# Relational graph layer on one core: ScalarE's row fetches handed to Pool, raw gathers paced by the table's groups

**Trace summary.** How to read it: one execution, slowest core, us unless ns; L and a number is a source line. 1 busy time by engine, 2 the same in 40 slices (tenths; PEclk the granted TensorE clock), 3 DMA queues, 4 the chain that set the end, 5 groups by cost and what they waited for, 6 DMA issues and landing times.

```text
span 2075.8 us, 36365 instructions
## 1 busy us (share of the span) xinstructions
PE 1544.0 (74%) x10568; PEld 1168.4 (56%) x10568; DVE 1311.6 (63%) x4142; ACT 342.6 (17%) x427; POOL 1554.0 (75%) x1646
## 2 busy tenths in 40 slices
PE   0027787877877878877878778788788777787787
PEld 0015565656655655665656556566666555566566
DVE  7755755756756666656666665665665766665654
ACT  5740201111111111110210210210111111111010
POOL 7777777777777777777777777777777777777775
PEclk9997988898898888888989898888888898888999
DMA  9964444444444444444444444444444444444443
GB/s 356 333 220 118 126 127 129 124 130 131 122 132 129 124 130 125 128 130 123 130 131 122 131 127 126 129 126 128 124 129 130 122 130 131 122 131 129 123 132 97
DMA packets 133927, 290.09 MB, mean 140 GB/s; under 512 B 34510, under 2 KB 77386, under 8 KB 130654
## 3 DMA queue, kind: packets, MB, share of 16 engines
q0 software_dynamic: 78624, 214.80, 35.9%
q10 hardware_dynamic: 49922, 54.25, 8.1%
q1 hardware_dynamic: 5180, 18.71, 2.6%
HBM read 262.02 MB, written 25.60 MB: 139 GB/s over the span
## 4 chain that ended last, share of the span: by engine, by line
POOL 56%; issue 19%; PE 13%; DMA 11%; DVE 1%; ACT 1%; DVEq 0%; POOLq 0%; SPq 0%; ACTq 0%
POOL rows L419 56%; PE psum L968 8%; DMA rows<-h_table,src_i 6%; DMA h_table<-room 4%; PE psum L1031 3%; PE psum L973 1%; DMA room<-x 1%; ACT psum L485 1%; DVE stats L623 0%; PE psum L961 0%; PE psum L1017 0%; DVE room L835 0%; DVE mv L630 0%; PE psum L939 0%; DVEq L822 0%
## 5 line engine op out<-in xcount | busy, mean ns | idle before, releaser
L419 POOL DMA_INDIRECT rows<-h_table,src_i x1542 | 1460.0, 947 | 472.6 <-issue 456.8
L835 DVE TENSOR_TENSOR room<-room,psum 128x256 f32 x1661 | 695.0, 418 | 645.6 <-PE psum L1031 522.4
L968 PE MATMUL psum<-w_sb,room 128*128 128x256 f32 x3104 | 1017.4, 447 | 4.2 <-DVE room L835 4.2
L1031 PE MATMUL psum<-onehot,rows 128*128 128x128 f16 x6260 | 671.2, 237 | 401.7 <-DMA rows<-h_table,src_i 399.3
L1031 PEld LDWEIGHTS psum<-onehot,rows 128*128 128x128 f16 x6260 | 465.2, 105 | 719.3 <-DMA rows<-h_table,src_i 566.3
L968 PEld LDWEIGHTS psum<-w_sb,room 128*128 128x128 f32 x3104 | 604.0, 222 | 55.3 <-issue 4.5
L760 DVE TENSOR_SCALAR onehot<-lane,base_i 128x128 f16<-128x128 f16 x1565 | 436.1, 280 | 65.2 <-DVE room L835 1.5
L508 ACT COPY room<-zeros 128x2048 f32<-128x2048 f32 x94 | 178.5, 1899 | 1497.7 <-DVE result L788 1393.6
L973 PE MATMUL psum<-w_sb,own_hT 128*128 128x256 f32 x384 | 119.8, 395 | 0.0
L408 POOL DMA_INDIRECT raw<-x,src_i x96 | 93.0, 969 | 31.2 <-issue 28.9
L1073 PE MATMUL psum<-unfit_p,ones 128*1 128x6 f32 x2 | 0.2, 168 | 114.7 <-DVE room L665 114.7
(11 more groups left out here) (68 smaller groups left out, 260.6 us busy)
## 6 DMA issues: line engine op xcount, KB each, us to landing
rows<-h_table ACTq DMA_DIRECT2D x2944, 1.0 KB
rows<-h_table,src_i POOLq DMA_INDIRECT x1542
own<-h_table ACTq DMA_DIRECT2D x97, 128.0 KB, 3.1
own_x<-x ACTq DMA_DIRECT2D x97, 128.0 KB, 3.3
out<-result ACTq DMA_DIRECT2D x97, 128.0 KB, 2.1
room<-x SPq DMA_DIRECT2D x12, 1024.0 KB, 7.8
h_table<-room ACTq DMA_DIRECT2D x12, 1024.0 KB, 7.5
w_sb<-weight SPq DMA_DIRECT2D x2, 1024.0 KB
```

Of the source, the lines that this page charges most:

```text
L419: nc.gpsimd.indirect_dma_start(out=rows[:, q % NB, :], out_offset=None, in_=table[:, :], in_offset=bass.IndirectOffsetOnAxis(ap=src_i[:, c ...
L835: nc.vector.tensor_tensor(window, window, sum_of(c).rearrange("p (a w) -> p a w", w=W), ALU.add).then_inc(added, 1)
L968: nc.tensor.matmul(bank[:, 0:D], nodes[:, m, :], w_sb[:, h, r, :], start=(m == 0), stop=False)
L1031: last = nc.tensor.matmul(sum_of(c)[:, h * P:(h + 1) * P], now[:, part * D + h * P:part * D + (h + 1) * P], onehot[:, k, :], start=(part = ...
```

**Timings so far.**

| | before |
|---|---|
| time, median of 3 runs (lowest to highest) | 2076.62 us (2076.61 to 2078.06) |
| the profiled execution: its time, its span | 2077.54 us, 2075.8 us |
| TensorE matmul busy | 1544.0 us (74%) |
| VectorE busy | 1311.6 us (63%) |
| ScalarE busy | 342.6 us (17%) |
| Pool busy | 1554.0 us (75%) |
| mean granted TensorE clock | 0.885 of full speed |

**Reference program.**

```python
h = jnp.maximum(_layernorm(x, axis=-1), 0.0)
hx = jnp.einsum('ni,rio->rno', h, weight)            # weight: 8 x 256 x 256
msg = hx[edge_type, src]                             # one message for each edge
agg = jax.ops.segment_sum(msg, dst, num_segments=N)  # summed at the destination
out = x + agg * 0.5 ** 0.5 + h_bias + (h @ loop_weight) * 0.5 ** 0.5
```

**Patch.** ScalarE fetches no rows: its list of sources, the two buffers, the preparation of the offsets and their semaphores are gone. Pool gathers all 1,565 chunks of the table, into 20 buffers. In the first stage Pool's raw gather number 18 + 7i waits until i + 1 of the table's groups are split. The one-hot matrices of the first 17 chunks still raise `onehot_ready`; later ones raise nothing, and TensorE has no wait on them.

```diff
-    NB = 18
-    AB = 2
+    NB = 20
...
-    SCALAR_K = 4
-    SCALAR_STEPS = range(7, STEPS - 1, 4)
...
+    FIRST_BEHIND, RAW_BEHIND = 18, 7
...
-        gathered = [c for c in range(E_CHUNKS) if not is_raw(c) and c not in listed]
+        gathered = [c for c in range(E_CHUNKS) if not is_raw(c)]
...
+        raw_behind = {FIRST_BEHIND + RAW_BEHIND * i: i + 1 for i in range(LN_GROUPS - 1)
+                      if FIRST_BEHIND + RAW_BEHIND * i < RAW}
...
+                if r in raw_behind:
+                    pool.wait_ge(s_split, raw_behind[r])
                 nc.gpsimd.indirect_dma_start(
                     out=raw[:, r, :], out_offset=None, in_=x[:, :],
...
-                    if t < len(SCALAR_ROWS) * len(scalar_chunks):
-                        fetch_rows(t)
...
             def make_onehot(c):
                 if is_raw(c):
-                    nc.vector.tensor_scalar(raw_onehot[:, :], lane[:, :], slot[:, c:c + 1], None, ALU.is_equal
-                                            ).then_inc(raw_onehot_ready, 1)
+                    made = nc.vector.tensor_scalar(raw_onehot[:, :], lane[:, :], slot[:, c:c + 1], None, ALU.is_equal)
                 else:
...
+                if c < K:
+                    made.then_inc(onehot_ready, 1)
...
-                split_sources()
-                list_offsets()
...
-                        if after % K == a and after < E_CHUNKS:
-                            pe.wait_ge(onehot_ready, table_chunks_before(min(after - a + b, E_CHUNKS)))
+                        if after == a:
+                            pe.wait_ge(onehot_ready, b)
...
-                        pe.wait_ge(raw_onehot_ready, s + 1)
...
-                turn_sources()
-                pe.wait_ge(onehot_ready, table_chunks_before(ONEHOT_GROUPS[0][1]))
+                pe.wait_ge(s_split, LN_GROUPS + 1)
+                pe.wait_ge(onehot_ready, ONEHOT_GROUPS[0][1])
```

More of the change, by code:

```diff
@@ L48, in relational_graph_layer @@
     FIRST_SOURCES = 512
-    SCALAR_K = 4
-    SCALAR_STEPS = range(7, STEPS - 1, 4)
-    SCALAR_ROWS = [(0, 32), (32, 64), (64, 96), (96, 128)]
-    ROW_BYTES = 4 * D
+    FIRST_BEHIND, RAW_BEHIND = 18, 7
     ONEHOT_GROUPS = [(0, 6), (6, 12), (12, 17)]
@@ L74, in relational_graph_layer @@
     table = nc.dram_tensor("h_table", (N, 2 * D), fp16, kind="Internal").ap()
[L76 to L81, removed]
     ctx = ExitStack()
@@ L114, in relational_graph_layer @@
         index_now = sb("index_now", [P, 1], i32)
[L115 to L118, removed]
+        rows = sb("rows", [P, NB, 2 * D], fp16)
         onehot = sb("onehot", [P, K, P], fp16)
@@ L195, in relational_graph_layer @@
         s_raw = [sem(f"raw_rows_landed{g}") for g in range(RAW_GROUPS)]
-        raw_onehot_ready = sem("raw_onehot_ready")
         s_key_room = sem("general_room_free")
@@ L227, in relational_graph_layer @@
         landed = [sem(f"rows_landed{b}") for b in range(NB)]
[L228 to L231, removed]
         onehot_ready = sem("onehot_ready")
@@ L277, in is_raw @@
             return c % K == K - 1 and c // K < RAW
-        gathered = [c for c in range(E_CHUNKS) if not is_raw(c) and c not in listed]
+        gathered = [c for c in range(E_CHUNKS) if not is_raw(c)]
         gather_of = {c: q for q, c in enumerate(gathered)}
-        def table_chunks_before(c):
-            return c - min(c // K, RAW)
+        raw_behind = {FIRST_BEHIND + RAW_BEHIND * i: i + 1 for i in range(LN_GROUPS - 1)
+                      if FIRST_BEHIND + RAW_BEHIND * i < RAW}
         def ring_slot(t):
@@ L528, in store_tile @@
                 act.dma_start(out[a:a + P - p, :], result[p:P, t % 2, :]).then_inc(stored[t % 2], 16)
[L530 to L541, removed]
             def copy_hT(t, to=own_hT):
@@ L578, in _ @@
                 scale_raw(0)
-                act.wait_ge(list_ready, 1)
                 for t in range(TILES - 2):
@@ L756, in make_onehot @@
                 if is_raw(c):
-                    nc.vector.tensor_scalar(raw_onehot[:, :], lane[:, :], slot[:, c:c + 1], None, ALU.is_equal
-                                            ).then_inc(raw_onehot_ready, 1)
-                else:
-                    nc.vector.tensor_scalar(onehot[:, c % K, :], lane[:, :], slot[:, c:c + 1], None, ALU.is_equal
-                                            ).then_inc(onehot_ready, 1)
+                    made = nc.vector.tensor_scalar(raw_onehot[:, :], lane[:, :], slot[:, c:c + 1], None, ALU.is_equal)
+                else:
+                    made = nc.vector.tensor_scalar(onehot[:, c % K, :], lane[:, :], slot[:, c:c + 1], None, ALU.is_equal)
+                if c < K:
+                    made.then_inc(onehot_ready, 1)
             def raw_statistics(g, k):
@@ L874, in general_chunk @@
                 dve.sem_inc(g_target, 1)
[L876 to L895, removed]
             dve.wait_ge(s_flag, 1)
@@ L945, in own_rows @@
                 pe.wait_ge(own_landed[t % 2], 16 * (t // 2 + 1))
-                if t == 0:
-                    pe.wait_ge(list_ready, 1)
                 turn_rows(t % 2)
@@ L985, in tile_product @@
                 product(products[t % 2], m, ring[:, :, ring_slot(t):ring_slot(t) + P], t + 1, own_hT if t < TILES - 2 else last_hT[0])
[L987 to L993, removed]
             def gates_of_next(c, i):
@@ L1019, in tensor_step @@
                     else:
[L1020 to L1027, removed]
+                        q = gather_of[c]
+                        pe.wait_ge(landed[q % NB], 16 * (q // NB + 1))
+                        now = rows[:, q % NB, :]
                         for i in range(2 * H):
```

**Outcome.** Run time went up by 1.3%.

| | before | after |
|---|---|---|
| time, median of 6 runs (lowest to highest) | 2076.78 us (2076.47 to 2078.06) | 2103.32 us (2102.0 to 2105.02) |
| ratio, 95% interval | | 1.0127, 1.0114 to 1.014 |
| the profiled execution: its time, its span | 2077.54, 2075.8 us | 2104.82, 2103.0 us |
| Pool busy; number of table gathers | 1554.0 us, 1,542 | 1575.7 us, 1,565 |
| TensorE matmul busy | 1544.0 us | 1569.9 us |

A forecast was written before the change was run, and what follows sets the result against it. Pool's gathers, one every 1.252 us, were taken to bound the kernel from the end of the first stage almost to the end. Sum: 2076.6 + 28.8 (23 more gathers) - 0.4 = 2105.0 us, range 2101 to 2108.

The forecast's parts named there:

- Pool bounds the kernel, one gather each 1.252 us, and the new ones come at the same pitch: From the first stage's end almost to the run's end, Pool's gather pitch of 1.252 us sets the time; 23 more follow it.
- Two more buffers buy nothing: At Pool's table gathers: only 52 gaps put down to TensorE, 0.3 us each, so Pool never truly waits for a buffer.
- ScalarE's fetches lay beside the path: During the table gathers: ScalarE's fetches do not slow Pool, 160 gathers in 200 us with them, 40 in 50 us without.
- the strongest way to the other side: Pool's table gathers: without ScalarE's fetches each starts 0.02 us sooner, 31 us in all, about 2074 us; chance of faster 0.02.
- The new waits of the raw gathers hold Pool little: First stage: seven gathers last 8.8 us, about a group's turn, so the waits hold Pool little, 1 us either way.
- All 23 gathers on the path, 28.8 us, and 0.4 us given back at the end: Pool's path to the end: 23 x 1.252 = +28.8 us, less 0.4 us, giving 2105.0 us.
- the 1 us allowed for the first stage: First stage, where raw gathers get new waits: an allowance of 1 us either way for Pool being held.
- The 0.4 us given back: The 18 us tail after Pool's last gather: less hurried TensorE may give back up to 1 us; 0.4 us in the sum.

**Why the prediction was right.**

The main cause of the slowdown is that Pool must issue 23 more indirect gathers, of which 22 count, and Pool's issue is what bounds the kernel from the end of the first stage to chunk 1617 of 1661. There the chain of waits, followed back from the last instruction, has Pool in it for the last time. Each gather takes 0.947 us of Pool and a gap of 0.3 us. With these gathers left out of the changed kernel (the messages of their edges are then missing) the time went from 2103.3 back to 2075.35 us, 0.9998 of the kernel before (0.9988 to 1.0007).

- **Pool bounds the kernel, one gather each 1.252 us, and the new ones come at the same pitch.** Right. The pitch, from the start of one gather to the start of the next, was 1.2517 us before and 1.2513 us after. With 45 of the changed kernel's gathers left out the time fell by 55.2 us, 1.255 us for each of the 44 ahead of the point where the chain leaves Pool.
- **What the profile counts as Pool's busy time.** It is the issue and not the transfer: a gather keeps Pool busy for 0.947 us, and its rows have landed 2.8 us (median) after its start. The Trainium skill, "Perfetto Trace Analysis", section "DMA Instruction — SWDGE (GPSIMD)", says that the profiler's end of such an instruction is where the descriptors have been generated, not where the data have moved. The trace agrees, with 0.947 us against 2.8 us. With a new gather each 1.25 us, the transfers overlap, while on Pool the gathers come one behind the other.
- **Two more buffers buy nothing.** Right as far as the traces show: the longest gap of a gather put down to TensorE was 0.3 us before and after, the ordinary gap, so no wait for a buffer made a gather late. A run with the number of buffers alone changed was not made.
- **ScalarE's fetches lay beside the path.** Right, but the count that it was read from was too coarse to show it. I compared 160 gathers in 200 us, with fetches, with 40 in 50 us, without. One gather in 40 is 0.03 us of pitch, more than the 0.02 us a gather by which, on the strongest way to the other side, the fetches would slow Pool. The later traces settle it: the pitch was 1.2517 us with the fetches and 1.2508 to 1.2513 us in the changed kernel and four variants of it, which have none, at most 0.0009 us less, or 1.4 us over the walk. Without the fetches and without the 23 gathers the kernel took 2075.35 us, against 2075.65 us for the kernel before on the same chip. The Trainium skill, "DMA: Bandwidth & Descriptors", section "SWDGE vs HWDGE vs iDMA", says that descriptors for DMAs issued from ScalarE are made in hardware and those of GpSimd's DMAs by software on its cores. The traces agree as far as the pitch goes: it was the same within 0.0009 us with and without ScalarE's fetches.
- **The new waits of the raw gathers hold Pool little.** Right. But for the first, which waited 2.2 us for the list of sources as before (2.3 us), no raw gather had a gap above 0.3 us. With only the 23 gathers handed to Pool (and 20 buffers), without these waits and with all raises of the one-hot matrices kept, the kernel took 2103.2 us against 2103.3 us for the whole change.
- **All 23 gathers on the path, 28.8 us, and 0.4 us given back at the end.** This step missed by one gather: 28.4 us net were forecast and 26.5 us measured (27.2 us between the two profiled executions, whose parts follow). I took the work that is TensorE's and VectorE's own to begin at Pool's last gather, 18 us before the end. It begins when the rows of chunk 1617 land. The gather of this chunk starts 69.5 us before the end, with 41 gathers still to be issued. So gathers behind that chunk cost nothing, and one of the 23 was among them. With 20 of the last 43 gathers left out, Pool started its last one 25.8 us sooner and the kernel took 2104.12 us, no less than with them. The right term is 22 x 1.2517 = 27.5 us. The rest of the 27.2 us is +0.9 us at the first table gather, within the 1 us allowed for the first stage and of open cause, -0.6 us from the start of chunk 1617's gather to the end (69.5 to 68.9 us), and about -0.6 us from the slightly shorter pitch (0.0004 us x 1,500). The 0.4 us given back was a guess within the 1 us allowed, and not worked out.

What gives each gather its gap of 0.3 us was not looked into.

**What to carry to other kernels.**

When one engine issues the same instruction at a fixed pitch nearly all the time and never waits for a buffer, the price of a change is the number of such instructions times the pitch, and work that another engine with time to spare did in its place is a real saving. Count only those instructions that come before the point where the chain of waits leaves the engine for the last time; the engine's last instruction is not that point. The share of busy time (75%) understates such a limit, since the gap before each instruction belongs to it. A count of instructions in a short stretch does not show a small change of the pitch; the first and last start over the whole walk do.

**What the runs showed of the hardware.**

- Pool's pitch for an indirect gather of 128 rows of 1 KB was nearly the same in all six kernels. With 2,944 DMAs of ScalarE beside it, it was 1.2517 us, and in the five kernels without them 1.2508 to 1.2513 us, averaged from the first start to the last.
- A gather kept Pool busy for 0.947 us, and its rows had landed 2.8 us (median) after its start.
- With 20 of the last 43 gathers left out, Pool's last gather started 25.8 us sooner and the end did not move. From 2060 to 2090 us of that kernel's 2101.4 us TensorE was busy for 5.74, 9.74 and 9.43 of 10 us, at granted clocks of 0.66, 1.00 and 1.00.
